# Third batch's norms and rotary steps moved into the head loop, and later steps of three batches interleaved with the last batch's

### What is the reference?

```python
# layer 1: cross attention, 16 heads, each batch on its own 2048 context rows plus one null key
q, k, v = heads(ln(x) @ Wq), heads(ln(ctx) @ Wk), heads(ln(ctx) @ Wv)
y  = softmax(q @ k.T / 4) @ v                     # per batch and head
x1 = x + ln(y @ Wo) * lno_s + lno_b
# layer 2: causal attention without softmax, 16 heads of 8, within each batch
u  = layernorm(x1)
q, k, v = split(u @ Wq.T + bq), split(u @ Wk.T + bk), split(u @ Wv.T + bv)
q, k = rope(rmsnorm(q) * w), rope(rmsnorm(k) * w)
z  = (square(q @ k.T / 8) * causal) @ v
x2 = x1 + u + z @ Wo.T
# layer 3: experts by position: 2 micro-batches (batches 0-1, 2-3) x 8 experts x 32 tokens
w  = layernorm(x2)
xa = layernorm(w) * g + b                          # then @ attn_w + attn_b + w
xa = xa @ attn_w + attn_b + w
h  = gelu(xa[m, e] @ w1[e] + b1[e])                # 32 x 512
y  = h @ w2[e] + b2[e]
out = x2 + gelu(y @ next_w + next_b)
```

### What was edited?

The two pairs of batches become three groups: batches 0 and 1, batch 2, batch 3. The norms, projection and half of the rotary work of group 1 (batch 2) go into steps 51 to 63; group 0's go earlier. The patterns of batches 0 to 2 stand between the averages of the last heads. After the loop, batch 3's steps alternate with output projection, norms and expert input of batches 0 to 2; the first layers of experts 0 to 3 come ahead of batch 3's output projection, and the output goes out in two halves (batches 0 and 2, then 1 and 3). To make room, 12 of 16 half-tiles of the expert weights' low part move from VectorE to GpSimd, ScalarE scales six of the raw weight tiles in place beforehand, the null-key subtraction is done once for four heads, and patterns, transposed parts and hidden values get other buffers. All causal cuts are on GpSimd (two were on VectorE). In the last three hunks (VectorE's and TensorE's order after the loop) the removed lines, which stand in the kernel above, are not shown again.

```diff
 (V_LN1S, V_LN1B, V_LNCS, V_LNCB, V_G, V_B, V_AB, V_NK, V_NV, V_B1) = range(10)
...
+        patt = [stage[:, k] for k in range(4)] + [pw[:, k, :] for k in range(2)]
+        PATT = (0, 1, 2, 3, 4, 5, 0, 1)
...
+        def stT(b):
+            flat = (qhf, qlf)[b // 2][:, 2048 + 512 * (b % 2):2560 + 512 * (b % 2)]
+            return flat.bitcast(F16).rearrange("p (s g n) -> p s g n", s=2, g=4)
+
+
+        ST_BANK = (4, 5, 2, 0)
+        S2 = (0, 1, 2, 0, 2, 0, 2, 0)
+        Z_BANK = 3
+
+        def scores2_of(hb_):
+            return psf[:, 1024 * S2[hb_]:1024 * S2[hb_] + 1024]
...
+            def norm_rs(name, g, e):
+
+                b, w = columns(g, 1), GROUPS[g][1] - GROUPS[g][0]
+                gp.wait_ge(S(name + "_var"), g + 1)
+                step(G.tensor_scalar(rs2[:, b], mv2[:, b, 1], 1.0, e, op0=ALU.mult, op1=ALU.add))
+                G.tensor_tensor(rs2[:, b], rs2[:, b], mhalf[:, 0:w], ALU.pow).then_inc(S(name + "_rs"), 1)
...
+            def weight_lo_gp(n_):
+
+                k, half = 2 + n_ // 2, n_ % 2
+                gp.wait_ge(S("w_hi"), k + 1)
+                hi, lo = split_of(k)
+                part = slice(512 * half, 512 * half + 512)
+                G.tensor_tensor(lo[:, part], raw_of(k)[:, part], hi[:, part], ALU.subtract).then_inc(S("w_lo_gp"), 1)
...
+            LOW_WEIGHTS_GP = (31, 32, 36, 37, 47, 48, 49, 50, 52, 57, 58, 59)
             for i in range(NHEADS):
                 low_parts(i)
                 for b, when in ROOTS.items():
                     if i in when:
                         ln_root(b, when.index(i))
+                if i in LOW_WEIGHTS_GP:
+                    weight_lo_gp(LOW_WEIGHTS_GP.index(i))
                 if i == 38:
                     norm_rs("y", 0, 1e-6)
                 elif i == 46:
                     norm_rs("x1", 0, 1e-5)
+                elif i == 51:
+                    norm_rs("y", 1, 1e-6)
                 elif i == 53:
                     cross_part(0)
+                elif i == 54:
+                    norm_rs("x1", 1, 1e-5)
                 elif i == 55:
                     gp.wait_ge(S("o_mm"), 3 * H)
                     G.memset(vz, 0.0).then_inc(S("vz_clear"), 1)
                 elif i == 56:
                     G.memset(st_flat, 0.0).then_inc(S("st_clear"), 1)
-
-            norm_rs("y", 1, 1e-6)
-            norm_rs("x1", 1, 1e-5)
-            causal_cut(0)
-            causal_cut(1)
-            cross_part(1)
-            causal_cut(2)
-            causal_cut(3)
-            causal_cut(5)
+                elif i == 61:
+                    cross_part(1)
+
+            for hb_ in range(6):
+                causal_cut(hb_)
+            cross_part(2)
+            causal_cut(6)
             causal_cut(7)
+            last_norms()
...
+            def weight_scale(k):
+
+                act.wait_ge(S(f"w_in{k % 4}"), 32 * (k // 4 + 1))
+                A.activation(raw_of(k), raw_of(k), ACT.Copy, scale=WSCALE).then_inc(S("w_scaled"), 1)
...
+                if i in (29, 33, 45, 47, 49, 53):
+                    weight_scale(2 + (29, 33, 45, 47, 49, 53).index(i))
+                elif i in (14, 16, 31, 34, 46, 48, 51, 55):
+                    weight_hi((14, 16, 31, 34, 46, 48, 51, 55).index(i))
+                if i == 53:
                     squares_of(0)
+                elif i == 56:
+                    root_rms(0)
+                elif i == 59:
+                    values(0)
+                elif i == 60:
+                    squares_of(1)
                 elif i == 61:
-                    values(0)
-
-            root_rms(0)
-            second_copies(0)
-            parts_T(0)
-            parts_T(1)
+                    second_copies(0)
+                elif i == 62:
+                    values(1)
+
+            root_rms(1)
             act.wait_ge(S("wm_ready"), 1)
+            act.wait_ge(S("w_lo_gp"), 12)
             square_pattern(0)
             square_pattern(1)
             square_pattern(2)
-            squares_of(1)
-            root_rms(1)
+            second_copies(1)
             square_pattern(3)
-            values(1)
-            second_copies(1)
-            for hb_ in range(4, 8):
-                square_pattern(hb_)
-
-            act.wait_ge(S("x2_var"), 1)
-            A.activation(sd3[:, :], mv2[:, :, 1], ACT.Sqrt, bias=eps[:, 4:5], scale=1.0 + 1e-5).then_inc(S("wh_sd"), 1)
-            root("x2", sd2[:, :], mv2[:, :, 1], 0)
+            act.wait_ge(S("stT_mm"), 3)
+            A.activation(stT(2).rearrange("p s g n -> p (s g n)"), ps[:, ST_BANK[2], :].bitcast(F16),
+                         ACT.Copy).then_inc(S("stT2"), 1)
+            act.wait_ge(S("pl_ready"), UNITS - 2)
+            square_pattern(4)
+            square_pattern(5)
+            late_root("y", 3, sd2, slice(3, 4), 1)
+            late_root("x1", 3, sd2, slice(3, 4), 0)
+            act.wait_ge(S("z_mm"), 6)
+            A.activation(zT[:, 0:3 * P], ps[:, Z_BANK, 0:3 * P], ACT.Copy).then_inc(S("zT_ready"), 1)
+            squares_of(2)
+            root_rms(2)
+            late_root("x2", 1, sd3, slice(0, 3), 4, 1.0 + 1e-5)
+            late_root("x2", 1, sd2, slice(0, 3), 0)
+            second_copies(2)
+            values(2)
+            square_pattern(6)
+            square_pattern(7)
+            act.wait_ge(S("xaT_mm"), 1)
+            A.activation(xah[:, 0:3 * P], ps[:, 6, 0:3 * P], ACT.Identity, bias=col[:, V_AB:V_AB + 1]).then_inc(S("xah_ready"), 1)
...
+                elif i == 51:
+                    out_moments(1)
+                elif i == 52:
+                    out_scaled(2)
+                elif i == 53:
+                    rope_cos(0)
+                elif i == 54:
+                    dve.wait_ge(S("y_rs"), 2)
+                    residual(1)
+                    residual_moments(1)
                 elif i == 55:
-                    rope_cos(0)
+                    rope_squares(0)
+                elif i == 56:
+                    rope_cross(0)
+                    dve.wait_ge(S("x1_rs"), 2)
+                    normalise(u, x1, rs2, "u_ready", batches(1))
+                elif i == 57:
+                    keep_sum(1)
                 elif i == 58:
-                    rope_squares(0)
-                    rope_cross(0)
+                    rope_sum(0)
+                elif i == 59:
+                    rope_high(0)
+                elif i == 60:
+                    rope_low(0, 0)
+                elif i == 61:
+                    rope_cos(1)
+                    rope_low(0, 1)
+                elif i == 63:
+                    rope_squares(1)
...
+            def null_args(g):
+
+                dve.wait_ge(S("m_ready"), 4 * g + 4)
+                heads = slice(4 * g, 4 * g + 4)
+                V.tensor_tensor(pnull[:, heads], negm[:, heads], nneg[:, heads], ALU.subtract).then_inc(S("null_arg"), 1)
...
+                if i % 4 == 3:
+                    null_args(i // 4)
...
+            parts_out(0)
+            parts_out(1)
             add_head(60)
             sum_out(61)
+            rope_sum(1)
             add_head(61)
+            rope_high(1)
+            rope_low(1, 0)
+            rope_low(1, 1)
             sum_out(62)
             add_head(62)
             sum_out(63)
             add_head(63)
+
+
+            last, first = slice(3, 4), slice(0, 3)
+            out_moments(2)
             out_scaled(3)
+            late_one_over(rs2, sd2, last, 1)
+            residual(2)
+            residual_moments(2)
+            late_one_over(rs2, sd2, last, 2)
+            normalise(u, x1, rs2, "u_ready", batches(2))
+            keep_sum(2)
+            tokens_out(2, 7)
+            dve.wait_ge(S("zo_mm"), 1)
+            step(V.tensor_tensor(x2[:, first], ps[:, 6, 0:3 * P].rearrange("p (b n) -> p b n", b=3), x1u[:, first], ALU.add))
+            projected(2, 7)
+            rope_cos(2)
+            values_out(2, ps[:, 4, 0:P])
+            settle()
+            rope_squares(2)
+            moments(x2, "x2", range(3))
+            rope_cross(2)
+            rope_sum(2)
+            rope_high(2)
+            rope_low(2, 0)
+            rope_low(2, 1)
+            late_one_over(rs3, sd3, first, 3)
+            normalise(wh, x2, rs3, "wh_ready", range(3))
+            parts_out(3)
+            dve.wait_ge(S("whT_mm"), 1)
+            V.tensor_scalar(wnT[:, 0:3 * P], ps[:, 2, 0:3 * P], V_col(col, V_G), V_col(col, V_B), op0=ALU.mult,
+                            op1=ALU.add).then_inc(S("wnT_ready"), 1)
+            late_one_over(rs2, sd2, first, 4)
+            normalise(w3, x2, rs2, "w3_ready", range(3))
+
...
+            hidden(0)
+            hidden(1)
+            dve.wait_ge(S("x2_rs"), 1)
+            for dst, r, name in ((wh, 0, "wh_ready"), (w3, 1, "w3_ready")):
+                V.tensor_scalar(dst[:, 3, :], x2[:, 3, :], mv2[:, 3, 0:1], rsy[:, r:r + 1], op0=ALU.subtract,
+                                op1=ALU.mult).then_inc(S(name), 1)
+            dve.wait_ge(S("whT_mm"), 2)
```

(198 more changed lines are left out.)

375 lines of the change are left out of this document (173 added, 202 removed).

### Where does the old version spend its time?

How to read it: one execution, slowest core, us unless ns; L and a number is a source line. 1 busy time by engine, 2 the same in 40 slices (tenths; PEclk the granted TensorE clock), 3 DMA queues, 4 the chain that set the end, 5 groups by cost and what they waited for, 6 DMA issues and landing times.

```text
span 479.5 us, 11746 instructions
## 1 busy us (share of the span) xinstructions
PE 434.4 (91%) x4717; PEld 322.4 (67%) x4717; DVE 399.1 (83%) x882; ACT 331.3 (69%) x411; POOL 311.0 (65%) x174
## 2 busy tenths in 40 slices
PE   4888999999999999999999999999999998747574
PEld 3744577667777777777776777777777776625353
DVE  5768899898989999998999999999799898456454
ACT  2555847887787899868779988787667887333323
POOL 1316557766777977777599777796779997433100
PEclk9678999999999999999999999999999999976658
DMA  8906979999999999999999999999999999900000
GB/s 270 347 1 117 168 155 153 204 170 177 185 180 187 181 186 200 197 198 183 192 200 195 213 199 205 207 195 196 195 191 204 196 181 196 194 3 1 1 1 23
DMA packets 276734, 79.71 MB, mean 166 GB/s; under 512 B 267415, under 2 KB 274376, under 8 KB 276296
## 3 DMA queue, kind: packets, MB, share of 16 engines
q1 hardware_dynamic: 274680, 76.87, 89.3%
q10 hardware_dynamic: 2000, 2.10, 1.4%
HBM read 11.58 MB, written 0.26 MB: 25 GB/s over the span
## 4 chain that ended last, share of the span: by engine, by line
PE 53%; DVE 17%; DMA 15%; POOL 6%; issue 4%; ACT 4%; POOLq 0%; ACTq 0%; SPq 0%; DVEq 0%
PE ps L1111 51%; DMA ring<-pl 8%; DVE mx L802 5%; DMA ring<-ph 5%; POOL pl L343 4%; DMA cs<-in_Wkv 2%; ACT ph L485 1%; ACT pw L476 1%; DVE cs L780 1%; DVE absorb L652 1%; DVE absorb L846 1%; PE ps L1197 1%; PE ps L1146 1%; ACT ring L565 1%; POOL ring L374 1%
## 5 line engine op out<-in xcount | busy, mean ns | idle before, releaser
L343 POOL TENSOR_TENSOR pl<-pw,ph 128x1024 f16<-128x1024 f32 x128 | 275.0, 2170 | 97.5 <-ACT ph L485 60.6
L1111 PE MATMUL ps<-ring,cs 128*128 128x128 f16 (+1 forms) x3200 | 190.0, 225 | 8.0 <-POOL ring L374 3.1
L1111 PEld LDWEIGHTS ps<-ring,cs 128*128 128x128 f16 (+1 forms) x3200 | 180.8, 100 | 12.9 <-POOL ring L374 4.1
L476 ACT ACTIVATE pw<-ps,negm 128x1024 f32<-128x1024 f32 x128 | 135.5, 1110 | 70.8 <-DVE negm L806 70.7
L802 DVE TENSOR_REDUCE mx<-ps 128x1 f32<-128x1024 f32 x128 | 153.8, 1219 | 16.5 <-PE ps L1111 14.1
L1111 PE MATMUL ps<-cs,qh 128*128 128x512 f16 x512 | 144.1, 384 | 4.0 <-ACT pw L476 1.7
L485 ACT ACTIVATE ph<-pw 128x1024 f16<-128x1024 f32 x128 | 128.0, 1053 | 9.7 <-DMA ring<-ph 9.6
L1111 PEld LDWEIGHTS ps<-cs,qh 128*128 128x128 f16 x512 | 48.0, 98 | 55.6 <-issue 9.8
L1111 PE MATMUL ps<-cs,ql 128*128 128x512 f16 x256 | 77.1, 383 | 0.0
L1111 PEld LDWEIGHTS ps<-cs,ql 128*128 128x128 f16 x256 | 25.2, 99 | 30.8 <-issue 1.1
L1111 PEld LDWEIGHTS ps<-wvo,osb 128*128 128x128 f32 x128 | 23.7, 190 | 13.5 <-DVE osb L819 5.5
(11 more groups left out here) (195 smaller groups left out, 357.3 us busy)
## 6 DMA issues: line engine op xcount, KB each, us to landing
cx<-in_ctx SPq DMA_DIRECT2D x3, 1024.0 KB, 11.9
cx<-in_w SPq DMA_DIRECT2D x8, 256.0 KB, 3.5
cs<-in_w SPq DMA_DIRECT2D x8, 256.0 KB, 3.4
cx<-in_ctx SPq DMA_DIRECT2D x2, 512.0 KB, 8.8
cs<-in_Wkv ACTq DMA_DIRECT2D x2, 512.0 KB, 9.2
ring<-ph SPq DMA_TRANSPOSE x64, 4.8
ring<-pl SPq DMA_TRANSPOSE x64, 4.9
cs<-in_Wo ACTq DMA_DIRECT2D x1, 512.0 KB, 12.7
```

The lines of the kernel that those rows point to most:

```text
L343: G.tensor_tensor(pl[:, i % 2, keys], pw[:, unit % 4, :], ph[:, i % 2, keys], ALU.subtract).then_inc(S("pl_ready"), 1)
L476: A.activation(pw[:, unit % 4, :], region(unit), ACT.Exp, bias=negm[:, i:i + 1]).then_inc(S("p32_ready"), 1)
L1111: return T.matmul(o, a, b_, start=start, stop=stop, **k)
```

### What were the times without the change?

| | |
|---|---|
| time, median of 3 runs | 482.52 us (478.38 to 483.18) |
| profiled execution, its own time | 481.27 us |
| span in the profile | 479.5 us |
| mean granted TensorE clock | 0.944 |
| PE (TensorE) busy | 434.4 us, 91% |
| DVE (VectorE) busy | 399.1 us, 83% |
| ACT (ScalarE) busy | 331.3 us, 69% |
| POOL (GpSimd) busy | 311.0 us, 65% |

### What did the forecast say?

TensorE was taken to set the pace in the loop, then a dependent chain with no engine full. That chain takes 45.5 us instead of 59.3, 14 less; about 5 given back: 474 us from 482.5, range 466 to 484.

### Did it help?

Faster: a run takes 2.5% less time than it did.

The changed kernel takes 467.68 us (467.24 to 469.47, four runs) against 480.45 us of the kernel before in as many runs: a ratio of 0.975, 95% interval 0.970 to 0.980. The profiled execution took 469.47 us, with a span of 467.7 us against 479.5.

What follows compares the result with a forecast made beforehand.

Steps and rivals of the forecast that it cites:

- The chain behind the loop: From the last DMA transpose's landing to the end: 45.5 us instead of 59.3, 14 us less, as only batch 3 walks all.
- the first, norms and projection of the last batches: From the last transpose's landing to the first pattern: 13 us instead of 14.2, one batch normalised instead of two.
- Rotary work and patterns: Second part behind the loop: 11 us instead of 16.0, rotary steps of one batch, two squares and cuts instead of eight.
- Output projection, norms and expert input: Third part behind the loop, after the patterns: 9 us instead of 13.3.
- Experts: Experts and output at the end: 12.5 us instead of 15.8, four experts' first layers done earlier and output halves overlapping.
- What is given back: About 5 us lost: VectorE's in-order queue behind the loop, and GpSimd's extra weight halves possibly delaying the last transposes.
- room in the loop: VectorE gets room in the head loop from fewer weight parts and one null subtraction in four; no size given.
- The way to the other side: Extra GpSimd and ScalarE work in heads 47 to 63 delays the last transpose 10 us or more; chain gains 6: 487 us.

### Why was the prediction right in direction and range, and where its steps missed?

The forecast was 474 us, in a range of 466 to 484, and the time fell from 480.45 to 467.68 us. The main cause is that after the last head one batch has to walk the dependent steps instead of all four: from the last head's accumulation to the end it is 37.9 us instead of 56.3, and 16.4 of these 18.4 us lie between that accumulation and the first expert layer behind the last batch's input (40.5 us before, 24.1 after). The head loop gave 5.3 us back.

**The chain behind the loop gets shorter because only batch 3 walks all of it.** The mechanism was right. It rests on three parts, and undoing each one shows it: with batch 2's norms and rotary steps put back behind the last head the kernel took 481.5 us, as before the change; with the patterns of batches 0 to 2 put behind the last head 476.2 us; with output projection, norms and expert input of all four batches put together behind batch 3's pattern, and with them all first expert layers, 477.3 us. Behind the last accumulation these took 54.3, 47.1 and 45.7 us instead of 37.9. The losses (16.4, 9.2 and 7.8) add up to more than the gain. By the order of the steps each part needs the one ahead of it: without batch 2's rotary work there is no third pattern to put between the heads, and without the three patterns there is nothing to project early. So the move into the loop is the part on which the others stand. The clock is part of these losses: with batch 2 put back TensorE was granted 0.50 from 431.6 to 461 us. The kernels put the steps back in one order each, and another order might lose less.

**The size of that gain: 14 us forecast, 18.4 measured.** The step that was mis-sized most is the first, norms and projection of the last batches: about 1 us less was forecast, since one batch is normalised instead of two. From the last accumulation to the projection with its bias added (VectorE) it took 10.6 us before and 5.1 after. The normalise explains 1.8 us of these 5.5: before, two took 2.16 us beside GpSimd's causal cuts, and now one takes 0.36 with GpSimd idle. In each of the two norms the root, 0.9 us on GpSimd, became 0.3 us on ScalarE and 0.2 us on VectorE. The sum had also left out that TensorE keeps its clock here: before, it was nearly idle from 427 to 431 us (0.96 of 4 us busy) and worked the projection at a granted clock of 0.50, its lower level of 1.2 GHz, 2.93 us for eight matmuls; in the changed kernel it was busy with averages, scores and weighting until 431.7 and did four in 0.82 us at 1.00 (2.4 GHz), 205 ns each instead of 366. That alone is 0.6 us; from 440 to 445 us it was granted 0.50 in the changed kernel too. Rotary work and patterns, up to the end of batch 3's weighting, came out about as forecast: 5 us less forecast, 4.7 measured. Output projection, norms and expert input behind them were to take 9 us instead of 13.3 and took 7.0: the three batches' output is added 4.2 us behind the last accumulation (434.1 us), with batch 2 behind the last head 24.0 us behind it.

**Experts: 3.3 us forecast, 2.0 measured, and for another reason than half of the one given.** The early first layers of experts 0 to 3 were to bring most of it. With them put back behind batch 3's input the kernel took 469.4 us, 1.7 more in the median (the intervals overlap), and the end of the trace was 1.1 us longer. From the first matmul behind that input to the last expert's output it takes 8.8 us before and after. Half of the first layers' matmuls is gone from that stretch, but the third low part of the hidden values stands behind the first half's expert output in VectorE's queue and starts at 459.38, though its Gelu halves were done at 457.3. What did shorten the experts' stage is the rest, where the output now goes in two halves: from the last expert's output to the end 4.9 us instead of 7.0. No run undid the halves alone.

**What is given back: 5 us forecast, 5.3 us measured in the loop, but not where it was forecast.** That the two numbers agree is luck. The prediction had GpSimd, with eight more halves of weight parts in the late heads, delay the low parts and with them the last transposes. That step failed: in the changed kernel no wait for a transpose lies on the chain behind the last head's largest score, and from that score to the last accumulation it takes 17.4 us with scores and squares of six of the eight half-batch patterns inside, 18.5 us before without any square. And VectorE's "room in the loop" turned out to be its opposite: the null subtraction, once in four steps on two tensors, lies 1155 ns on VectorE on average (221 to 2081), 18.5 us in all against 13.1 us for the 64 single ones of 205 ns with a scalar operand.

Two places make 4.8 of the 5.3 us. At step 3 the subtraction of 1.98 us stands ahead of what TensorE waits for, and 1.8 us are lost. Steps 55 to 57 take 14.7 us instead of 11.6, and there it is batch 2's normalise, which lay 3.89 us on VectorE beside a busy GpSimd and 0.34 us with GpSimd idle. With only the subtraction put back to one per step the kernel took 465.4 us; the normalise took 2.15 us, steps 55 to 57 12.8, and the 5.3 us lost in the loop became 1.2 (from step 0's to step 63's largest score 373.1 us; 371.9 in the kernel before). How a subtraction that stands in step 55 would change the normalise of step 56 is not settled. With batch 2 out of the loop steps 55 to 57 took 11.0 us. So most of what the loop paid is VectorE waiting beside GpSimd, and TensorE did not always set the pace there.

The Trainium skill, "SBUF — State Buffer", section "Who interferes with whom", says that a VectorE instruction with two SBUF inputs contends with a GpSimd instruction that reads SBUF, and that one with at most one SBUF input outside the 2-port modes does not. The traces agree for the subtraction: with two tensors it takes up to 2.08 us, with a scalar 0.20 to 0.21 us in all of 64 cases. By that rule the four-head form was no saving in a loop whose GpSimd is nearly full. The normalise has one tensor input and did wait; no run here shows in which mode it ran.

**The way to the other side** (the late heads held back by 10 us, a gain of 6 in the chain) did not come about: the loop lost 5.3 us and the chain gained 18.4.

### What carries over to other kernels?

When several items share one dependent tail, count what the last item alone must walk once the others' steps fit into earlier waits, and find the step on which the overlap stands: here the third batch's norms in the loop, without which the kernel was no faster than before. Count how long an instruction lies on its engine in the place where it will run, and not how many are saved: one two-tensor instruction beside a busy GpSimd took longer (1155 ns) than four with a scalar (4 times 205). Work done early pays only if the queue behind it lets it through: here the early expert layers brought about 1 us.

### What did the hardware show that was not expected?

A VectorE instruction can wait through more than one of GpSimd's. The 128x128 normalise that started at 372.47 us lay there while a low part ended and a memset followed at 374.48, and ended only at 376.36, the memset at 376.27; in the kernel with one subtraction per step the same instruction, started at 368.89, ended at 371.04, just behind the low part's end at 370.96, with the memset at 370.90 beside it for 0.1 us. It is no accident of one execution: it lay 3.89 us in all five profiled executions with batch 2 in the loop and one subtraction for four heads. Why it got in there and not in the first case is not settled.

The same wait did not always cost the same. In six profiled executions with the four-head subtraction TensorE waited 2.0 us for VectorE at step 3. Step 4's largest score came 32.1 or 32.2 us behind step 0's in three of them and 33.7 or 33.8 us in the other three; with one subtraction per step it was 30.4 us, as before the change. The difference is the clock: in the slower three the mean granted clock of the 3 us behind that wait was 0.51 to 0.61, in the others 1.00, and in the one with the first layers of experts 0 to 3 put back the two matmuls behind the wait took 2.04 us instead of 1.13. The same happened at a later wait of 2.7 us, in step 56 of the kernel with the steps of all four batches put together: the 48 matmuls behind it took 4.47 us instead of 2.84 (mean granted clock 0.72 in the 2.9 us from 377.1 us). These two places are 2.8 of the 3.6 us by which the loop of that execution was longer than the changed kernel's.
